# Two large matrix products in blocks of four row tiles: the order in which the two halves of k are run

### What does this kernel compute?

```python
def reference(x, ...):
    x = x + layernorm(attention(layernorm(x)))      # ends with out @ w_o
    x = x + layernorm(ffn(layernorm(x)))
    return x

# end of the attention: out is (rows, NH * VD) = (rows, 4096), w_o (4096, 4096)
out @ w_o

# ffn: 4096 inputs, 4096 outputs, a gated low-rank part of 8 experts x rank 16
base_out = xf @ W_base.T + b_base
lora_out = einsum('ner,eor->no', h * combine, B_stack) * SCALING
base_out + lora_out
```

### What does the change do?

`part_of` now gives tile by tile for every block: part i is half i % 2 of k for tile i // 2, so the four units of a block are finished at parts 1, 3, 5 and 7. ScalarE's copies out of PSUM in stages 0 and 1 move to those parts. The waits, the loads, the buffers and the number of instructions stay.

```diff
     def part_of(st, b, i):
 
-        return (i % 2, i // 2) if (st, b) == (3, NOB - 1) else divmod(i, 4)
+        return i % 2, i // 2
...
-                    if st < 2 and i >= 4:
-                        n = 32 * st + 4 * b + i - 4
+                    if st < 2 and i % 2 == 1:
+                        tt = i // 2
+                        n = 32 * st + 4 * b + tt
                         wait_unit(s, n)
-                        s.copy(out=zr[st][:, i - 4, b * OBW:(b + 1) * OBW],
-                               in_=MB[i - 4][:]).then_inc(s_cev, 1)
+                        s.copy(out=zr[st][:, tt, b * OBW:(b + 1) * OBW],
+                               in_=MB[tt][:]).then_inc(s_cev, 1)
```

### What does the profiler show before the change?

One profiled execution on the slowest core, in us unless ns is written; L12 is line 12 of the kernel. 1 busy time (PEld: TensorE's weight loads), 2 busy tenths in 40 slices (PEclk: granted clock), 3 DMA queues, 4 the chain that ended last, 5 costly groups with the idle time before them and its releaser, 6 DMA issues.

```text
span 2522.7 us, 39089 instructions; the slowest of 8 cores (2509.2 to 2522.7 us)
## 1 busy us (share of the span) xinstructions
PE 2403.7 (95%) x14064; PEld 1113.4 (44%) x14064; DVE 1248.6 (49%) x1724; ACT 1087.3 (43%) x1223; POOL 241.3 (10%) x427
## 2 busy tenths in 40 slices
PE   2999998999999999999999997999999998999997
PEld 1555443444444444444444442444444544444443
DVE  2883002777777677777777774110222343342325
ACT  2773113666666666666666664100222221112002
POOL 0111000111101111111101110000000000011100
PEclk8999999999999999999999998999999999999998
DMA  9676621666676667666676548644655655557665
GB/s 224 194 202 111 111 50 19 81 81 82 82 95 86 81 79 91 81 82 82 82 95 86 63 58 163 195 150 151 206 194 184 200 183 172 192 196 254 218 220 201
DMA packets 41275, 339.23 MB, mean 134 GB/s; under 512 B 5632, under 2 KB 5632, under 8 KB 18432
## 3 DMA queue, kind: packets, MB, share of 16 engines
q0 software_dynamic: 24384, 159.50, 40.2%
q1 hardware_dynamic: 16704, 177.22, 20.8%
HBM read 429.07 MB, written 92.27 MB: 207 GB/s over the span
## 4 chain that ended last, share of the span: by engine, by line
PE 86%; DMA 5%; DVE 3%; ACT 2%; issue 2%; DVEq 0%; POOL 0%; ACTq 0%; SPq 0%; POOLq 0%
PE MB L1104 33%; PE Qb L680 9%; PE SL L618 8%; PE PC L706 8%; PE UP L276 7%; PE SL L627 5%; PE KVb L659 5%; PE KVb L666 4%; PE KP L251 4%; DMA xh<-xb 2%; DMA wp<-wo_s 1%; ACT PT L779 1%; DMA xp<-xb 1%; DVE oc L884 1%; PE SB L1130 1%
## 5 line engine op out<-in xcount | busy, mean ns | idle before, releaser
L779 ACT ACTIVATE PT<-SL,negB 128x1024 bf16<-128x1024 f32 x512 | 569.7, 1113 | 337.2 <-PE SL L627 188.9
L876 DVE TENSOR_TENSOR acc<-acc,PT 128x1024 f32<-128x1024 f32 x416 | 511.5, 1230 | 242.9 <-ACT PT L779 237.3
L1104 PE MATMUL MB<-wp,ln2T 128*128 128x512 bf16 x2048 | 458.1, 381 | 1.2 <-DVE ofh L1380 1.2
L1104 PE MATMUL MB<-wp,out_all 128*128 128x512 bf16 x2048 | 448.5, 381 | 8.9 <-DMA wp<-wo_s 8.9
L680 PE MATMUL Qb<-q_cT,wqb 128*128 128x512 bf16 x1152 | 323.8, 380 | 2.2 <-DVE q_nT L831 1.3
L706 PE MATMUL PC<-PT,v 128*128 128x512 bf16 x1024 | 308.0, 379 | 14.3 <-DVE oc L884 11.6
L1104 PEld LDWEIGHTS MB<-wp,out_all 128*128 128x128 bf16 x2048 | 200.1, 98 | 248.1 <-issue 13.2
L618 PE MATMUL SL<-q_nT,k_nT 128*128 128x512 bf16 x1024 | 304.5, 379 | 2.8 <-DVE negB L860 1.5
L1104 PEld LDWEIGHTS MB<-wp,ln2T 128*128 128x128 bf16 x2048 | 200.3, 98 | 240.4 <-issue 7.0
L1383 DVE BATCH_NORM_STATS2 stt<-ofh 128x6 f32<-128x512 bf16 x128 | 88.8, 694 | 345.2 <-ACT ofh L1233 338.3
L276 PE MATMUL UP<-ln1T_own,wqa 128*128 128x512 bf16 x768 | 169.7, 379 | 0.0
(11 more groups left out here) (146 smaller groups left out, 2040.1 us busy)
## 6 DMA issues: line engine op xcount, KB each, us to landing
wp<-wo_s SPq DMA_DIRECT2D x32, 2048.0 KB, 9.7
wp<-wb_s SPq DMA_DIRECT2D x32, 2048.0 KB, 9.7
xh<-xb SPq DMA_DIRECT2D x32, 1024.0 KB, 7.2
wo_s<-wo POOLq DMA_DIRECT2D x16, 2048.0 KB, 20.4
wb_s<-wbt POOLq DMA_DIRECT2D x16, 2048.0 KB, 20.6
wqb<-wqb POOLq DMA_DIRECT2D x16, 1152.0 KB, 15.0
xp<-xb POOLq DMA_DIRECT2D x64, 256.0 KB, 9.6
wqa<-wqa POOLq DMA_DIRECT2D x12, 1024.0 KB, 8.1
```

The lines of the kernel that those rows point to most:

```text
L779: s.activation(out=PT[e % NPT], in_=SL[slot_of(r)][:], func=AF.Exp, bias=negB[h % 2], scale=CSCALE).then_inc(s_exp, 1)
L876: v.tensor_tensor(out=acc_b if r == KT - 1 else acc_f, in0=acc_f, in1=PT[e % NPT], op=ALU.add).then_inc(s_add, 1)
L1104: inst = t.matmul(MB[tt][:], act, WP[pc % 3][:, k2, :], start=(k == 0), stop=(k == 31 and st < 2))
```

### What were the times without the change?

| | |
|---|---|
| time, median of 3 (lowest, highest) | 2537.6 us (2522.26, 2869.65) |
| the profiled execution's own time | 2524.26 us |
| its span, slowest core | 2522.7 us (cores: 2509.2 to 2522.7) |
| PE busy | 2403.7 us, 95% |
| DVE, ACT busy | 1248.6 us (49%), 1087.3 us (43%) |
| share of the chain that ended last: PE | 86% |
| of it PE at L1104, the matmuls of the two products | 33% |
| L1104 matmuls, first to last start | 1556.1 to 2504.0 us |
| mean granted TensorE clock, by core | 0.985 to 0.991 |

### What was expected?

TensorE was taken to bound the stretch. The time before, 2524, plus 76 for boundary waits net of the router's product, 1 for the start of stage 0 and 20 for the clock gave 2621 us, range 2590 to 2700.

### What happened to the run time?

Slower: a run takes 2.0% more time than it did.

The kernel became slower by about 2%: the median is 2576.9 us (4 runs) against 2529.9 us (4 runs, one more than in the table above) of before, and the ratio is 1.0205 with a 95% interval of 1.0178 to 1.0232, which lies clear of 1 and on both sides of 1.02.

What follows compares the result with a forecast made beforehand.

Steps and rivals of the forecast that it cites:

- TensorE bounds the stretch: In the stretch of the two products, matmuls follow each other at 48 in 10 us; a part takes 3.3 us.
- no work is added: Over the whole change: it adds no work and only moves the reads of the weight pieces.
- evictions were hidden: Over the changed blocks: evictions were hidden already, so the change gains nothing there.
- The window between the release of a buffer and the read of its new piece: At block boundaries: two parts, 6.7 us, from the end of part 6 to the next block's part 1.
- A landing of 9.7 us: At 31 block boundaries: median landing 9.7 us against 6.7, a wait of about 3.0 us each, 93 us in all.
- the way to the other side: At the boundaries: loads land in 7.7 us, waits 1.0 us, 23 us in all, about 2550 us; within 2% had chance 0.04.
- The router's product shortens eight of the waits: At eight of the 31 boundaries: the product comes between, 2.1 us each, taking 17 us back and leaving 76.
- The start of stage 0, 1 us: At the start of stage 0: the second piece and the last head are needed earlier, about 1 us.
- 20 us for a granted clock that falls at six boundaries: At six boundaries where other transfers delay the load: the clock falls to 0.66 over 10 us, 3.4 us lost each.
- Nothing is gained: Over the whole kernel: no time won back by the change, as evictions were hidden already.

### Why was the prediction right in kind and wrong in size?

The main cause of the measured outcome is that TensorE waits at block boundaries for the block's second weight piece. Its buffer is freed one part before the block ends and it is read one part after, a window of 6.7 to 6.9 us, while it lands in 7.7 us or more: 24 waits, 43.2 us, in a span that grew by 46.3. With only this piece cut from 2 MB to 1 MB, and nothing else of the changed order, the kernel took 1.0004 of the time before (0.9993 to 1.0015); with the other piece cut it stayed at 1.0168. With the tiles taken in pairs, which widens the window to four parts, it took 1.0029.

The forecast was 2621 us, in 2590 to 2700; the executions behind the ratio took 2570.6 to 2578.7, below the range. Point by point:

- TensorE bounds the stretch, no work is added, evictions were hidden and nothing is gained there: right. The instruction counts are the same, and with the cut piece the whole loss went although ScalarE and VectorE did the same work in the same parts.
- The window between the release of a buffer and the read of its new piece, two parts or 6.7 us: right. Landing less wait is 6.7 us in stages 0 and 1 and 6.9 in stages 2 and 3. (A part takes 3.45 us and not 3.3; that was made up by 0.2 us between release and issue and between landing and read.)
- A landing of 9.7 us, and so 3.0 us for each wait without the router's product: this is the step that failed. At those 23 boundaries the second piece landed in 8.6 us on average, and the waits were 1.83 us each: 42.2 us in place of 69. The 9.7 is the median of all 64 pieces of before, among them many that ran beside other transfers; after the change the pieces in the narrow window are mostly clear of them. That is a part of the difference only: in stage 0, where no other queue is at work, the second pieces took 8.7 to 9.4 us before and 7.7 to 8.6 after, and why is not shown. As a wait is landing less window, an error of 1.1 us in the landing is one of 40% in the wait. The least landing, 7.7, named as the way to the other side with a time of 2550, was nearer for many boundaries (the last of stage 0 waited 1.0 to 1.2 us), and the range left out all between 2550 and 2590, where the time fell.
- The router's product shortens eight of the waits, 0.9 us each left, 7 us: the product did shift the read by 2.1 us, and with the shorter landings seven of the eight waits vanished and one was 1.0 us.
- The start of stage 0, 1 us: the second piece was waited for 4.5 us, and the first, for no reason in the change, 2.3 us less than before, net 2.2.
- 20 us for a granted clock that falls at six boundaries: mis-sized. It fell at four of them, for 1.7 us and not 3.4 each, 6.8 us; and before had falls as well, one of 3.4 us behind the wait of 6.3 us that is gone. The whole difference is about 2 us.
- "Nothing is gained": not so. Two waits of before are gone, 6.3 us for ScalarE's norm ahead of the transposes and 1.2 us for VectorE, 7.5 us given back. The norm waited for a 1 MB store that took 14.0 us when issued together with a weight piece and 4.8 us at its new place.

The sum as measured: 42.2 + 1.0 + 2.2 - 7.5, and 0.3 for a longer wait on the router's gate, is 38.2 us of waits; with 2 for the clock, 6 of the 46.3 remain. Each wait costs a little more than its own length: in stage 0 the second pieces were issued 29.70 us apart around the wait of 1.91 and 28.88 apart around one of 1.10, which leaves 27.79 us without the wait, against 27.63 before. At 0.16 us for each of 24 waits that is an estimate of 3.9 us, close to what a matmul takes longer alone (379 ns) than in a stream (216 ns, 27.63 us by 128). About 2 us stay unexplained.

The 7.5 us given back and the 3.9 us of this estimate were in no term and partly offset each other. Without the 7.5 the time would still have been below 2590 us, so it is the landing that decided.

The Trainium skill, DMA: Bandwidth & Descriptors, section Anatomy of one DMA, fits a transfer that GpSimd issues as 2.0 us plus the bytes at 436 GB/s; for 2 MB that is an estimate of 6.8 us. The pieces here are SyncE's, with eight cores loading at once, and on the profiled core none of the changed kernel landed under 7.7; the measurement decides, as by that fit the boundaries would have cost next to nothing.

### What carries over to other kernels?

Reordering work over a ring of buffers adds no instruction and can still cost, since it moves the last read of one buffer towards the first read of what replaces it. Count the time from that release to that read and set it against the landing of exactly those transfers, in the stretch and company in which they will run; a median over all loads mis-sizes a wait that is a small difference of two times. Where such a window is too narrow, an order in between (here two tiles at a time) may widen it at no cost in buffers.

### What did the runs show of the hardware that was not expected?

- A load of 2 MB landed in 7.8 us with GpSimd's queue empty and in 12.5 us with it at a third of the transfer engines; with the tiles taken in pairs, one load issued together with a piece of x took 16.8 us.
- A store of 1 MB from GpSimd took 14.0 us when a 2 MB load of SyncE was issued 0.1 us behind it (the load took 13.3), and 4.8 us when the next load came 1.2 us behind it.
- Loads of 1 MB took 5.0 to 6.3 us in stage 0, by the medians of the eight cores, where loads of 2 MB at the same place took 7.8 to 7.9: half the bytes need two thirds to four fifths of the time.
- In stage 0, where no other queue is at work, the second piece's landing fell from boundary to boundary, 8.6, 8.4, 8.1, 8.0, 7.9, 7.8, 7.7 us, and the waits from 1.91 to 1.04; before, the second pieces in the same stretch stayed at 8.7 to 9.4 behind a first one of 10.5. Over the eight cores the medians in stage 0 were 7.9 to 10.0 us before and 7.8 to 7.9 after. The eight cores drifting apart in their phases would do this, but no run here tests it.
- Waits of 2.1 and 2.3 us, in the same kernel, were followed by a lower granted clock (0.83 over 10 us) at 2142 and 2525 us; waits of 2.5, 2.3 and 2.1 us at 1830, 2339 and 2434 were not.
